# Attention contexts normalised block by block through a 0/1 product, and key/query stacks stored ready to load

## The diff under test

The set no longer divides. The output tile of a set, contexts and denominators together, goes to DRAM in one store. The row work reads contexts and the 32 denominators of a block, inverts these, spreads them over the partitions with a product by a 0/1 matrix (`strip`) into PSUM, and multiplies. The pieces of queries and keys are stored in six copies instead of three, in the order of the stack, so that a stack is loaded in 2 or 3 transfers instead of 6 or 9. Value products and the copy of the output come one score later; the spans of the row work start earlier, and its later blocks stand 9 steps apart instead of 7.

```diff
+Q_BLOCKS, K_BLOCKS = ((0, 1, 2), (3, 4), (5,)), ((0, 3, 5), (1, 4), (2,))
...
-                        sp.dma_start(q_part(io, 0, part, m // 3, m % 3), piece[:]).then_inc(s_keep[m % 3], 16)
+                        for n in Q_BLOCKS[part]:
+                            sp.dma_start(q_block(io, 0, n, m // 3, m % 3), piece[:]).then_inc(s_keep[m % 3], 16)
...
-VALUES_AT = ((3, 7, 11), (3, 6, 10), (3, 6, 10, 14))
-OUTPUT_AT = 5
+VALUES_AT = ((4, 8, 11), (4, 7, 11), (4, 7, 11, 15))
+OUTPUT_AT = 6
...
-D_HOPS = ["d_high", "d_low", "d_project", ...
+D_HOPS = ["d_invert", "d_spread", "d_norm", "d_high", "d_low", "d_project", ...
...
-            Plan((0, 9), FIRST_HOPS, range(6, 8)), Plan((0, 7, 14, 21), LATER_HOPS, range(0, 4)),
-            Plan((0, 7), LATER_HOPS, range(4, 6)), Plan((0, 7), LATER_HOPS, range(6, 8))]
-SPAN = [(SCORE0[9] + 12, SCORE0[20] + 8), (SCORE0[20] + 10, SCORE0[27]), (SCORE0[27] + 2, SCORE0[35] + 8),
-        (SCORE0[35] + 10, SCORE0[41] + 8), (SCORE0[41] + 12, SCORE0[48] - 2)]
+            Plan((0, 9), FIRST_HOPS, range(6, 8)), Plan((0, 9, 18, 27), LATER_HOPS, range(0, 4)),
+            Plan((0, 9), LATER_HOPS, range(4, 6)), Plan((0, 7), LATER_HOPS, range(6, 8))]
+SPAN = [(SCORE0[9] + 4, SCORE0[20] + 8), (SCORE0[20] + 10, SCORE0[27]), (SCORE0[27] + 2, SCORE0[35] + 8),
+        (SCORE0[35] + 4, SCORE0[41] + 8), (SCORE0[41] + 4, SCORE0[48] - 2)]
...
-                row = 0
-                for part in range(PARTS):
-                    copies = PARTS - part
...
-                        sp.dma_start(stack[into, slot, n * REP * QUART:(n + 1) * REP * QUART],
-                                     q_rows.unsqueeze(1).to_broadcast([HD, copies, REP * QUART])).then_inc(s_stack[slot], 16)
...
+                for n, quarter in enumerate(quarters):
+                    sp.dma_start(stack[0:STACK, slot, n * REP * QUART:(n + 1) * REP * QUART],
+                                 q_rows[:, quarter, h0:h0 + REP, :].rearrange("r h t -> r (h t)")).then_inc(s_stack[slot], 16)
+                k_rows = io[f"k_stack{layer}"].rearrange("b (r g) t -> (b r) g t", g=NKV)
+                sp.dma_start(stack[0:STACK, slot, K_AT:K_AT + n_keys], k_rows[:, g, 0:n_keys]).then_inc(s_stack[slot], 16)
...
-            def take_den(X):
-            def put_rden(X):
-            def take_inv(X):
-            def put_ctx(X):
+            def put(X):
+                layer, c, g = X // (KINDS * NKV), kind_of(X), X % NKV
                 sp.wait_ge(s_ob, X + 1)
+                sp.dma_start(io[f"ctx{layer}"][P * g:P * (g + 1), QUERIES[c][0] * P:QUERIES[c][1] * P],
+                             ob[X % 2][:, 0:queries(X)]).then_inc(s_out[X % 2], 16)
...
+                heads = io[f"ctx{layer}"].rearrange("(h r) t -> h r t", h=NH)[:, :, i * P:(i + 1) * P]
+                sp.dma_start(den[i % 2][:], heads[:, HD, :]).then_inc(s_ctx[i % 2], 16)
+                for k in range(KC):
+                    sp.dma_start(ctx_raw[i % 2][:, k, :], heads[NH // KC * k:NH // KC * (k + 1), 0:HD, :]
+                                 ).then_inc(s_ctx[i % 2], 16)
...
-            def divide(X):
-                pool.wait_ge(s_inv, 16 * REP * (X + 1))
...
+            def d_invert(layer, i):
...
+                nc.vector.reciprocal(rden[:], den[i % 2][:]).then_inc(s_rden, 1)
+
+            def d_norm(layer, i):
+                dve.wait_ge(s_spread, NB * layer + i + 1)
+                nc.vector.tensor_tensor(ctx_raw[i % 2][:].rearrange("p k t -> p (k t)"),
+                                        ctx_raw[i % 2][:].rearrange("p k t -> p (k t)"), regions["A"],
+                                        ALU.mult).then_inc(s_norm, 1)
...
+            def d_spread(layer, i):
+
+                pe.wait_ge(s_rden, NB * layer + i + 1)
+                out = opened(layer, "d_spread", i)
+                for k in range(KC):
+                    last = nc.tensor.matmul(out[:, k * P:(k + 1) * P], strip[:, k, :], rden[:], start=True, stop=True)
+                last.then_inc(s_spread, 1)
```

More of the change, by code:

```diff
@@ L136, with q_block, k_block @@
           "p_vb", "r_hi", "r_lo", "r_mid", "r_end"]
[L139 to L146, removed]
+def q_block(io, layer, part, quarter, u):
+    return io[f"q_stack{layer}"][quarter, u, part].rearrange("f p t -> p f t")
+Q_BLOCKS, K_BLOCKS = ((0, 1, 2), (3, 4), (5,)), ((0, 3, 5), (1, 4), (2,))
+BLOCKS = 6
+def k_block(io, layer, part, quarter):
+    return io[f"k_stack{layer}"][part, :, quarter * QUART:(quarter + 1) * QUART]
 def first_phase(nc, name, const, v_of, io):
@@ L210, in _ @@
                     if m % 3 < 2:
-                        sp.dma_start(q_part(io, 0, part, m // 3, m % 3), piece[:]).then_inc(s_keep[m % 3], 16)
-                    else:
-                        sp.dma_start(k_part(io, 0, part, m // 3), piece[:, 0, :]).then_inc(s_keep[m % 3], 16)
+                        for n in Q_BLOCKS[part]:
+                            sp.dma_start(q_block(io, 0, n, m // 3, m % 3), piece[:]).then_inc(s_keep[m % 3], 16)
+                    else:
+                        for n in K_BLOCKS[part]:
+                            sp.dma_start(k_block(io, 0, n, m // 3), piece[:, 0, :]).then_inc(s_keep[m % 3], 16)
             for n in range(3):
-                sp.wait_ge(s_keep[n], 16 * PARTS * (NB // 2))
+                sp.wait_ge(s_keep[n], 16 * BLOCKS * (NB // 2))
         @block.scalar
@@ L242, in rope_high @@
                 if m >= 3:
-                    act.wait_ge(s_keep[m % 3], 16 * PARTS * (m // 3))
+                    act.wait_ge(s_keep[m % 3], 16 * BLOCKS * (m // 3))
                 nc.scalar.copy(pieces[m % 3][0][:, 0:width, :], turned[m % 3][:, 0:width, :]).then_inc(s_high, 1)
@@ L453 @@
 CAUSAL0 = from_zero([len(DIAGONAL[kind_of(x)]) for x in range(SETS)])
-STACK_DMAS = from_zero([3 * PARTS if kind_of(x) == 0 else 2 * PARTS for x in range(SETS)])
+STACK_DMAS = from_zero([3 if kind_of(x) == 0 else 2 for x in range(SETS)])
 SLOTS = 4
@@ L507 @@
 E_BANK, E_SINCE = ring(len(IN_E), EARLY_E, 1, E_BUFS)
-D_HOPS = ["d_high", "d_low", "d_project", "d_project1", "d_project2", "d_project3", "d_copy", "d_stats", "d_rstd", "d_w", "d_apply", "d_add",
+D_HOPS = ["d_invert", "d_spread", "d_norm", "d_high", "d_low", "d_project", "d_project1", "d_project2", "d_project3", "d_copy", "d_stats", "d_rstd", "d_w", "d_apply", "d_add",
           "d_next"]
@@ L537 @@
 SLOTS_AFTER = slot_places()
-REGION = {"d_project": "A", "f_mix": "A", "p_va": "A", "f_turn": "B", "f_logits": "B", "f_turn_w": "B", "a_turn": "B",
+REGION = {"d_spread": "A", "d_project": "A", "f_mix": "A", "p_va": "A", "f_turn": "B", "f_logits": "B", "f_turn_w": "B", "a_turn": "B",
           "p_q0a": "B", "p_q1a": "B", "p_ka": "B", "m_turn": "B", "m_logits": "B", "m_count": "B"}
@@ L580, in core_phase @@
         regions = {"A": psA[:], "B": psB[:]}
-        (s_ones, s_unit, s_max, s_nm, s_m, s_m3, s_mTp, s_mT, s_mrow, s_sc, s_p, s_causal, s_pv, s_ob, s_den, s_rden,
-         s_rden_out, s_inv, s_on) = map(
+        (s_ones, s_unit, s_max, s_nm, s_m, s_m3, s_mTp, s_mT, s_mrow, s_sc, s_p, s_causal, s_pv, s_ob) = map(
             sem, ("s_ones", "s_unit", "s_max", "s_nm", "s_m", "s_m3", "s_mTp", "s_mT", "s_mrow", "s_sc", "s_p", "s_causal",
-                  "s_pv", "s_ob", "s_den", "s_rden", "s_rden_out", "s_inv", "s_on"))
+                  "s_pv", "s_ob"))
         s_out = [sem(f"s_out{n}") for n in range(2)]
@@ L603, in core_phase @@
         ctx_raw = [r.sb(f"ctx_raw{n}", [P, KC, P]) for n in range(2)]
+        den = [r.sb(f"den{n}", [NH, P]) for n in range(2)]
+        rden, strip = r.sb("rden", [NH, P]), r.sb("strip", [NH, KC, P])
         ctx_hi, ctx_lo = ([r.sb(f"{name}{n}", [P, KC, P], F32R) for n in range(2)] for name in ("ctx_hi", "ctx_lo"))
         s_ctx = [sem(f"s_ctx{n}") for n in range(2)]
-        s_ctx_hi, s_ctx_lo, s_proj, s_copied = map(sem, ("s_ctx_hi", "s_ctx_lo", "s_proj", "s_copied"))
+        s_rden, s_spread, s_norm, s_ctx_hi, s_ctx_lo, s_proj, s_copied = map(
+            sem, ("s_rden", "s_spread", "s_norm", "s_ctx_hi", "s_ctx_lo", "s_proj", "s_copied"))
         yd, ya, o0 = (r.sb(n, [P, H]) for n in ("yd", "ya", "o0"))
@@ L643, in core_phase @@
         gsum, gden, grec = (r.sb(n, [P, NB, 1]) for n in ("gsum", "gden", "grec"))
-        (s_counts, s_pos, s_place, s_chosen, s_slot8, s_slot, s_wk, s_tab, s_rows, s_pre, s_mTt, s_mTc, s_glog, s_ge, s_gd,
+        (s_counts, s_pos, s_place, s_chosen, s_slot8, s_slot, s_wk, s_tab, s_pre, s_mTt, s_mTc, s_glog, s_ge, s_gd,
          s_sg, s_s20, s_g8, s_rep, s_g20, s_gm, s_gc, s_gsum, s_gden, s_grec, s_cw) = map(
-            sem, ("s_counts", "s_pos", "s_place", "s_chosen", "s_slot8", "s_slot", "s_wk", "s_tab", "s_rows", "s_pre",
+            sem, ("s_counts", "s_pos", "s_place", "s_chosen", "s_slot8", "s_slot", "s_wk", "s_tab", "s_pre",
                   "s_mTt", "s_mTc", "s_glog", "s_ge", "s_gd", "s_sg", "s_s20", "s_g8", "s_rep", "s_g20", "s_gm", "s_gc",
                   "s_gsum", "s_gden", "s_grec", "s_cw"))
```

(78 more changed lines are left out.)

28 lines of the change are left out of this document (2 added, 26 removed).

## What the kernel has to compute

```python
scores = jnp.einsum('bqhd,bkhd->bhqk', q, k) * SM_SCALE          # layer 0; layer 1 alike
scores = jnp.where(mask[None, None], scores, jnp.finfo(scores.dtype).min)
probs = jax.nn.softmax(scores, axis=-1)
ctx = jnp.einsum('bhqk,bkhd->bqhd', probs, v).reshape(B, S, HIDDEN)
out = jnp.einsum('bsh,oh->bso', ctx, w_dense) + b_dense
...
x = x + _layernorm(_L0_attn_ref(_layernorm(x, axis=-1), ...), axis=-1)
x = x + _layernorm(_L0_ffn_ref(_layernorm(x, axis=-1), ...), axis=-1)
x = x + _layernorm(_L1_attn_ref(_layernorm(x, axis=-1), ...), axis=-1)
x = x + _layernorm(_L1_ffn_ref(_layernorm(x, axis=-1), ...), axis=-1)
```

## Where the time went without the edit

| | |
|---|---|
| median of three runs | 1357.52 us |
| the profiled execution, its own time | 1351.41 us |
| its span in the trace | 1349.7 us |
| mean granted TensorE clock | 0.893 |
| TensorE busy | 1046.1 us (78%) |
| VectorE busy | 802.2 us (59%) |
| ScalarE busy | 657.1 us (49%) |
| GpSimd busy | 451.5 us (33%) |
| TensorE busy from 80 to 900 us | 686.3 of 820 us |
| TensorE busy from 900 to 960 us | 20.6 of 60 us |
| TensorE busy from 960 us on | 293.5 of 390 us |

### Its profile

One profiled execution on the slowest core, in us unless ns is written; L12 is line 12 of the kernel. 1 busy time (PEld: TensorE's weight loads), 2 busy tenths in 40 slices (PEclk: granted clock), 3 DMA queues, 4 the chain that ended last, 5 costly groups with the idle time before them and its releaser, 6 DMA issues. The chain is left out here.

```text
span 1349.7 us, 24270 instructions
## 1 busy us (share of the span) xinstructions
PE 1046.1 (78%) x8262; PEld 717.6 (53%) x8262; DVE 802.2 (59%) x1768; ACT 657.1 (49%) x1278; POOL 451.5 (33%) x774
## 2 busy tenths in 40 slices
PE   0957778789899999788988787963289999898930
PEld 0954444345546556344645344432189888798820
DVE  2657566477787676477767555721336555565536
ACT  2323556365565564355555335651036556565611
POOL 2342344332233233234423231241211444444423
PEclk9988999799999999798999768986589999999975
DMA  5123223311213112322232322111145767767554
GB/s 181 52 82 99 77 76 92 92 45 39 67 34 96 43 43 59 92 58 55 65 93 58 34 30 50 35 25 32 65 178 159 243 220 231 241 224 237 176 183 144
DMA packets 109556, 138.57 MB, mean 103 GB/s; under 512 B 41799, under 2 KB 75079, under 8 KB 106000
## 3 DMA queue, kind: packets, MB, share of 16 engines
q1 hardware_dynamic: 100112, 115.22, 29.4%
q0 software_dynamic: 9344, 22.07, 5.3%
HBM read 111.48 MB, written 30.31 MB: 105 GB/s over the span
## 5 line engine op out<-in xcount | busy, mean ns | idle before, releaser
L1103 DVE TENSOR_REDUCE b_mraw<-b_psU 128x1 f32<-128x512 f32 (+2 forms) x728 | 379.1, 551 | 197.7 <-PE b_psU L1341 109.0
L944 ACT ACTIVATE b_pt<-b_psE 128x512 f32<-128x512 f32 (+2 forms) x604 | 323.3, 558 | 291.2 <-PE b_psE L1366 287.9
L1338 PE MATMUL b_psU<-b_stack 96*128 96x512 bf16 (+2 forms) x728 | 251.0, 351 | 27.9 <-DVE b_mraw L1103 13.6
L1366 PE MATMUL b_psE<-b_stack 99*128 99x256 bf16 (+1 forms) x1208 | 228.0, 277 | 42.6 <-ACT b_pt L944 34.5
L1386 PE MATMUL b_psO<-b_pt,v 128*32 128x256 f32 (+3 forms) x2304 | 168.8, 408 | 31.6 <-POOL b_pt L839 27.5
L1366 PEld LDWEIGHTS b_psE<-b_stack 99*128 99x128 bf16 x1208 | 94.9, 103 | 136.1 <-ACT b_pt L944 72.0
L1338 PEld LDWEIGHTS b_psU<-b_stack 96*128 96x128 bf16 x728 | 73.7, 101 | 128.5 <-DVE b_mraw L1103 63.7
L1938 PE MATMUL m_psG<-m_x_hi,m_gu_hi 128*128 128x256 f32 x480 | 140.3, 292 | 0.6 <-DVE m_z L1868 0.6
L1938 PE MATMUL m_psG<-m_x_lo,m_gu_hi 128*128 128x256 f32 x480 | 137.6, 287 | 0.0
L1938 PE MATMUL m_psG<-m_x_hi,m_gu_lo 128*128 128x256 f32 x480 | 137.5, 287 | 0.0
L863 POOL TENSOR_TENSOR b_ob<-b_ob,b_inv 128x256 f32<-128x256 f32 (+1 forms) x48 | 43.5, 907 | 229.3 <-DMA b_inv<-rden_scratch 229.2
(11 more groups left out here) (260 smaller groups left out, 1944.5 us busy)
## 6 DMA issues: line engine op xcount, KB each, us to landing
m_raw_gu<-in_gu SPq DMA_DIRECT2D x27, 1024.0 KB, 5.0
m_raw_dn<-in_dn SPq DMA_DIRECT2D x27, 512.0 KB, 4.6
b_stack<-q_parts_scratch SPq DMA_DIRECT2D x64, 96.0 KB, 2.7
b_stack<-q_parts_scratch SPq DMA_DIRECT2D x64, 64.0 KB, 2.3
b_inv<-rden_scratch SPq DMA_DIRECT2D x64, 64.0 KB
c_ctx_raw<-ctx_scratch SPq DMA_DIRECT2D x16, 256.0 KB, 3.3
b_inv<-rden_scratch SPq DMA_DIRECT2D x128, 32.0 KB
q_parts_scratch<-a_piece SPq DMA_DIRECT2D x24, 128.0 KB, 2.0
```

The source lines that it names most:

```text
L944: nc.scalar.activation(pt[at % P_BUFS][:, j, 0:width], psE[E_BANK[E_AT["score", k]]][:, 0:width], ACT.Exp, scale=SCALES[X // (KINDS * NKV) ...
L1103: nc.vector.tensor_reduce(raw, psU[U_BANK[u]][:, 0:nk], AX.X, ALU.max).then_inc(s_max, 1)
L1338: last = nc.tensor.matmul(out[:, 0:nk], stack[0:STACK, slot, q0:q0 + P], stack[0:STACK, slot, k_at:k_at + nk], start=True, stop=not diagonal)
L1366: last = nc.tensor.matmul(psE[E_BANK[E_AT["score", k]]][:, col:col + to - q0], stack[rows, slot, k_at:k_at + P], stack[rows, slot, q_at:q_ ...
```

## Expected

TensorE, the busiest engine in attention, was taken to lose time to short waits on other engines. From 1357.5 us, less 25 (attention), 10 (end of attention) and 2 (start), the forecast was 1320 us, range 1292 to 1345.

## On the chip

New time over old: 0.9507, so faster.

The kernel after takes 1293.11 us (median of four runs, 1291.45 to 1294.59), against 1357.86 us for the kernel before on the same chip. The ratio is 0.9507, with a 95% interval of 0.9454 to 0.9559: 4.9% faster. The traced executions are 1349.7 and 1292.1 us long, 57.6 us apart.

What follows compares the result with a forecast made beforehand.

Steps and rivals of the forecast that it cites:

- short waits on other engines: Attention stage, 80 to 900 us: TensorE, about 84% busy, loses time to these, not to transfers of stacks.
- the price of the masks' wait: Attention: value products wait 24.0 us for GpSimd, whose divide stands ahead of the masks; most of it expected to go.
- Value products one score later: Attention: with the divide removed, most of 36 us of TensorE waits go, and a few us more: 35 us.
- Attention was to gain 25 us: Attention stage: 35 us of waits gained, 10 us charged for new products and multiplications, about 25 us net.
- The start was to gain 2 us: Start: piece stores cost 5 us more; nine stack loads instead of twenty-seven give that back and about 2 us beyond.
- The rows after attention were to gain 10 us of 12: Last value product to first cast: 21 us become about 9; 12 us gained, 10 kept.
- The new way: End of attention: one store, five loads, reciprocal, product and multiplication, about 9 us in all.
- the products: Sixteen new 0/1 products on TensorE: 11 us in all, priced from four transposes taking 0.66 us.
- The rival: Row work: TensorE and VectorE wait for late contexts and denominators, about 90 us over 64 waits; 1375 us, slower 0.08.

## Looking back

### Why the prediction was right in direction and too small

- **The main cause of the outcome**, the largest that experiments single out, is the number of transfers that SyncE's queue had to issue, and the prediction gave it no more than 2 us, at the start. It said that TensorE loses time to short waits on other engines, not to transfers of stacks: this step failed. With the stacks stored and loaded in the new way alone, and the divide left as it was, the kernel was 2.2% faster (interval 1.4 to 3.1%) of the 4.9% in all, and attention ended 28.0 us earlier; with the same layout but the old number of transfers, no gain clear of noise was left (0.3%, in an interval that holds none). The moved normalisation with the new spans gave 1.1% alone, the later values 0.5%. In sets 2 to 7 of 48, early in the first layer, where no row work is done yet, the kernel before issued 119 transfers, 65.0 us of issuing in 74.9 us; after, 29 transfers and 14.3 us in 53.5 us.
- The second step that failed is the price of the masks' wait, put down to the divide ahead of them in GpSimd's queue. The wait of 24.0 us was real and went away (1.4 us are left), but in sets 2 to 7 it was a link and not the only bound. With the divide made free of its wait TensorE's idle time there fell from 17.1 to 8.3 us, yet the sets took 69.8 us: the matmuls ran at a granted clock of 0.85 instead of 0.91, for a reason that is not shown, and issuing 118 transfers took 63.0 us of the queue, more than the 53.5 us that these sets take in the kernel after.
- The divide did cost where the row work of the second layer runs. With it freed, sets 39 to 41 took 61.6 us instead of 77.6; in the kernel after they take 55.9. The prediction had this mechanism but only for the masks; here GpSimd's norms stood behind the divide, and more than half of the gain in these sets with the divide freed, 9.0 of 16.2 us, was TensorE's matmuls at a higher granted clock, which was at 0.69 there (between its levels of 1.2 and 2.4 GHz, 0.5 and 1) and is 0.85 after.
- Value products one score later were to take away most of 36 us of waits together with the divide's removal. These waits did fall, from 36.0 to 10.1 us, but moving the values alone made the kernel 0.5% faster (0.2 to 0.9%), and the wait for masks in the first sets stayed at 16.8 us (18.0 before).
- Attention was to gain 25 us; it gained 50.1 us from 907.2 to 857.0, of which 5.3 us come from the earlier start.
- The start was to gain 2 us and gained 5.3. The reasoning holds, the size was too small: the stores cost 3.6 us more, six fewer issues for the first stack and the smaller queue gave back more. With the new layout and the old number of transfers the start gained only 1.0 us.
- The rows after attention were to gain 10 us of 12. The way to the first cast became 8.4 us shorter, and to the expert stage 6.0 us. The new way was put at about 9 us and took 12.6; reciprocal, product and multiplication made 3.8 us of it, of which the product took 2.07 us after TensorE had been idle. In all, the products took TensorE 21.2 us, 1.15 us in most blocks and 2.07 in three, where 11 us had been forecast from four transposes of 0.66 us, and the reciprocals 14.9 us where 48 small ones had taken 10.4.
- The rival, row work that waits for late contexts and denominators, is real but small. It was priced at some 90 us of waits (and 1375 us, where 90 less the 60 that were to be covered would have made about 1387); in attention TensorE waited three times for a reciprocal of a block, 14.3 us in all. Sets 10 to 22 lost 16.1 us, but 13.0 of them are matmul time and not waits. With the normalisation moved to the row work, and stacks and values as before, they lost 18.4 us, with the new stacks alone 4.1. The clearest wait is in set 20, which took 9.1 us longer and where VectorE waited for a block:

```profile
418.58 0.94 DVE L1091 RECIPROCAL c_rden<-c_den 32x128 f32<-32x128 f32 x1 [6.48 <-DMA c_ctx_raw<-ctx_scratch]
```

  and TensorE waited 6.2 us with it. In sets 10 to 13 TensorE hardly waits for another engine; the granted clock is 0.77 to 0.85, against 0.90 and three times 1.00 before, and the four sets take 68.8 instead of 61.4 us; what lowered it is not shown.
- The 15.1 us of sets 23 to 38 appear in the kernel after alone, in no kernel with a part of the change. 8.0 of them are TensorE's matmuls, at a granted clock of 0.97 instead of 0.91, and 7.1 its idle time; why stays open.

The Trainium skill, page "DMA: Bandwidth & Descriptors", section "Issuing engines are not separate DMA queues", says that transfers started by different engines share the same DMA engines, and that issuing from several saves only the sequencer's issue time, "which is usually small relative to the DMA itself". In sets 2 to 7 of the kernel before it was not small: 65.0 of 74.9 us, in which the DMA engines were busy for a share of 0.32. Here the measurement decides.

### What to carry to other kernels

Add up the rows of the queue that issues transfers, stretch by stretch, and set the sum beside the time that the engines need there; a queue in program order that is 87% busy, as here before, can be the bound even when the waits that a profile lists first are those of one engine for another. A wait that a profile names first may be only a link: free it alone, and if the stretch hardly shortens, look for what else is full, and at the granted clock: with the divide freed, a lower clock took back 3.7 of the 8.8 us of idle time that TensorE was spared in sets 2 to 7. Two changes that relieve the same queue did not add (in sets 2 to 7 the new stacks gained 18.5 us alone and the moved normalisation 20.3, together 21.4); two that act in different places largely did (new stacks and freed divide brought the end of attention forward by 41.6 us, of 51.3 alone).

### What was not expected of the hardware

An issue on SyncE's queue did not cost more for a large transfer: in most rows it took 0.42 to 0.61 us for each of the old stack transfers of 16 to 96 KB, and 0.31 to 0.43 us in the kernel after for the new ones, of which those for queries carry 192 KB. Single rows are longer in both kernels, up to 2.28 and 1.83 us for two transfers, the pause between them included. The Trainium skill, page "Perfetto Trace Analysis", section "DMA Instruction — HWDGE (DVE, Sync)", says that such an instruction's time in the profile ends when the sequencer is free again and leaves out the data movement. The trace agrees: the four loads of reciprocals took 1.82 us of queue at 762.95, and the divide's wait for them ended at 778.07.

A reciprocal of 32 x 128 numbers took VectorE 0.93 us, one of 128 x 16 only 0.25 us, although it has half as many numbers in all: the longer rows of a partition went with the longer time.
